# Relative-position products on all 128 rows and columns of TensorE, first-layer scores on 128 rows, and a different POOL list

## The chip, the cores and the metric

The kernel runs on the eight cores of one Trainium2 chip. Each core holds one image of the batch and runs the same program; the cores exchange nothing. The time is device microseconds of the slowest core. In the text PE is TensorE, PEld its weight loads, DVE VectorE, ACT ScalarE, POOL GpSimd, SP the engine that only issues transfers.

## The reference

Two transformer blocks over 16 x 16 tokens of 192 channels, 12 heads of 16, with attention in windows of 14 x 14. The first block rotates queries and keys, the second adds relative-position terms to the scores.

```python
attn = softmax(einsum('bhqd,bhkd->bhqk', q * hd ** (-0.5), k))      # block 1, after apply_rot_embed_cat(q), (k)
...
attn = einsum('bhnd,bhmd->bhnm', q * scale, k)                      # block 2
rel_h = einsum('bnhwc,hkc->bnhwk', rq, Rh)                          # Rh = rel_pos_h[idx], 14 x 14 x 16
rel_w = einsum('bnhwc,wkc->bnhwk', rq, Rw)
attn = softmax(attn + rel_h[..., :, None] + rel_w[..., None, :])
out = einsum('bhnm,bhmd->bhnd', attn, v)
...
h = layer_norm(x)
x = x + gelu(h @ fc1 + b1) @ fc2 + b2
```

## The kernel before

The program is written out by hand: each engine has one list, in the order of the source, and the lists meet at semaphores. `for l in range(LAYERS)` runs over the two blocks; I call l = 0 the first layer and l = 1 the second. The 256 tokens stand in two tiles of 128 and in window order, so that the first 196 (NM) are the large window.

A layer on PE is: transposes of the normalised tokens (L789, L790), queries and keys (`project_qk`, L795 and L796), transposes of the query and key stacks (`transpose_stacks`, L824), scores for the row maxima (`scores`, L893, 12 units of two heads), the transposed scores with the maximum subtracted by a second product (`scores_T`, L924 and L925, 12 heads), probabilities times values (`weighted_values`, L943 and L946), the output transposes (L957, L969), the projection (`project`, L982), then the perceptron (`hidden`, L998, and `down`, L1009). `keep_clock` (L1016) places products of ones between them, so many at each place as the table WARM says.

A query or key stack is 64 (ST) rows a head: the high part, the low part and the mask columns. In the first layer two heads share a stack, one in rows 0 to 63 and one in rows 64 to 127, and a score product takes the 64 rows of its head (`operands`). In the second layer a stack has one head in rows 0 to 63, and the rows from 64 hold the relative terms and, on the key side, the one-hot tables that a transfer (`hot`) puts there.

`relative_products` makes these terms in seven PSUM banks. Its weights are one 32-column (RB) table of `RW`, its moving operand the queries of a row or column of the window, read as [14 columns, 12 heads] or [3 rows, 12 heads]:

```python
mm(o[:, r], RW[:, (first + r) % WS, :], q[:, r], start=r == 0, stop=False)           # L849
last = mm(o[:, :, c::WS, :], RW[:, WS + c, :], q[:, :, c::WS, :], start=False, ...)  # L851
```

ACT (`relative_high`) and DVE (`relative_low`) copy each bank's result to the rows from 64 of `QT`. After it come `project_v` for one tile, `scores`, and `padding_products` (L863, 12 products of 128 x 128 weights with 36 columns).

POOL has the reciprocal deviations (`inverse_deviation`), the mask columns (L755), the `hot` transfer (L759), half of the rotation (`sine_half`, L655), for which DVE waits in `rotated`, and then a list of preparations: scaled projection weights, the split of the perceptron's weights into high and low parts (`split_fc1`, L682 and L686), and the tables of the second layer (`split_tables`, L707 to L717). Its next step that others wait for after the list is the deviation of the first layer's second norm.

`put_stacks` copies the transposed stacks from PSUM (ACT L519, DVE L253): in the first layer whole banks of 128 x 512, one call each, shared out between ACT and DVE by `put_parts`.

Of the kernel before, what the change touches and what calls it, by code (L numbers as in the profile page):

```python
# [17 lines left out]
ALU = mybir.AluOpType  # L18
# [53 lines left out]
def build(nc, d, out):  # L72
    ctx = ExitStack()
    with ctx:
# [9 lines left out]
        def sharing(name, shape, dt):  # L84

            with ExitStack() as other:
# [18 lines left out]
        W1 = each("W1", [P, 2, F])  # L105
        WF = each("WF", [P, 4, F], dt=F32R)
# [5 lines left out]
        RW = sb("RW", [ST, 2 * WS, RB], F32R)  # L112
# [11 lines left out]
        xn = each("xn", [P, 2, C], 2 * LAYERS)  # L124
        XG = each("XG", [P, 2, NT], 2 * LAYERS)
# [3 lines left out]
        QS, KS = sb("QS", [P, 2, NH, ST], F32R), sb("KS", [P, 2, NH, ST], F32R)  # L129
        QT = sb("QT", [P, NH, NT], F32R)  # L130
        KT = sb("KT", [P, NH, NT], F32R)
        QP, KP = QT[:, 0:PAIRS, :], QT[:, PAIRS:NH, :]
# [27 lines left out]
                 "ones", "hot", "rw", "pad")  # L160
        in_ = {n: sem(f"in_{n}") for n in loads}
        (warm, cleared, sine_signed, pads_set, layer_scaled, down_scaled, wf_high, wf_split, rw_high, rw_split,
         pad_high, pad_split, ones_set) = (sem(n) for n in ("warm", "cleared", "sine_signed", "pads_set", "layer_scaled",
                                                  "down_scaled", "wf_high", "wf_split", "rw_high", "rw_split",
                                                  "pad_high", "pad_split", "ones_set"))
# [30 lines left out]
        def put_parts(l, keys, b, act):  # L196

            if l == 0:
                return [None] if ((b + keys) % 2 == 0) == act else []
            if b == N_STACK - 1:
                return [0, 1] if act == (keys == 0) else []
            return [0] if act else [1]
# [42 lines left out]
        def put_bank(l, keys, b, part, copy):  # L249

            src = bank[STACK_BANKS[keys][b]][:].rearrange("p (m t) -> p m t", m=2)
            if part is None:
                return copy((KP if keys else QP)[:, 2 * b:2 * b + 2, :], src)  # L253
# [38 lines left out]
        def _(dve):  # L292
# [156 lines left out]

            def result(l):  # L450
# [16 lines left out]
            for l in range(LAYERS):  # L467
# [27 lines left out]
                for u in range(4 * GROUPS):  # L495
# [6 lines left out]
                    if l and u == 6:  # L502
                        padding_exp_sums()
                normalise(l, 0)
# [137 lines left out]
        def _(pool):  # L642
# [35 lines left out]
            def split_fc1(l):  # L678

                pool.wait_ge(in_[f"wf{l}"], 16)  # L680
                for r in range(2):
                    last = g_.tensor_scalar(WF[l][:, 2 * r, :], W1[l][:, r, :], 1.0, None, ALU.mult)  # L682
                last.then_inc(wf_high, 1)
                pool.wait_ge(wf_high, l + 1)
                for r in range(2):
                    last = g_.tensor_tensor(WF[l][:, 2 * r + 1, :], W1[l][:, r, :], WF[l][:, 2 * r, :].bitcast(F32),  # L686
# [534 lines left out]
```

## Time and profile before

| | us |
|---|---|
| median of 2 timed runs | 134.3 (133.92 to 134.67) |
| profiled execution | 134.35 |
| its span, core 0, the slowest | 132.6 |
| spans of the eight cores | 123.9 to 132.6 |
| around the span | 1.75 |

The span goes from the first to the last instruction of a core; 134.35 less 132.6 leaves 1.75 us outside it. The cores differ by 8.7 us in one execution of one program, which the granted clock of their TensorE has to be read for. The clock has two levels, 1.2 GHz (shown as 0.50) and 2.4 GHz (1.00).

### The profile page before, as it was taken

How to read it: one execution, taken by the hardware profiler on the slowest of the kernel's cores; microseconds unless marked ns; L12 is line 12 of the kernel's file. 1: busy time of each engine (PE TensorE's matmuls, PEld its weight loads, DVE VectorE, ACT ScalarE, POOL GpSimd, SP SyncE). 2: the span in 40 equal slices, each digit the busy share in tenths (PEclk: the TensorE clock that was granted, in tenths of full speed). 3: DMA queues.
4: the chain of work that ended last, by engine and by line, in shares of the span. 5: the costliest groups of instructions: out<-in, count | busy, mean ns of one | idle time of the engine just before them, and what ended most of it. 6: DMA issues, size and time to landing. Idle time of an engine off the chain costs nothing.

```text
span 132.6 us, 2028 instructions; the slowest of 8 cores (123.9 to 132.6 us)
## 1 busy us (share of the span) xinstructions
PE 122.1 (92%) x778; PEld 95.6 (72%) x778; DVE 63.1 (48%) x158; ACT 47.9 (36%) x101; POOL 48.1 (36%) x60
## 2 busy tenths in 40 slices
PE   6679997999999999987998999999999998988992
PEld 6623686676855755966996388988989985776991
DVE  5353699957530103375027389655387412574002
ACT  0070224030653334104562377440134864414330
POOL 0195599999999940051006000000022311060000
PEclk9985569855555555999999999655557999998699
DMA  3899999961000000000000000000000000000001
GB/s 75 210 227 307 313 247 249 283 228 55 0 0 0 2 5 0 0 0 0 5 0 0 2 0 0 5 0 0 0 0 5 2 0 0 5 0 0 0 0 59
DMA packets 3625, 7.57 MB, mean 57 GB/s; under 512 B 352, under 2 KB 2016, under 8 KB 3616
## 3 DMA queue, kind: packets, MB, share of 16 engines
q1 hardware_dynamic: 2464, 5.93, 15.7%
q10 hardware_dynamic: 368, 0.74, 2.9%
q0 software_dynamic: 784, 0.79, 2.8%
q8 instruction: 6, 0.10, 0.3%
q14 instruction: 3, 0.02, 0.1%
HBM read 7.25 MB, written 0.20 MB: 56 GB/s over the span
## 4 chain that ended last, share of the span: by engine, by line
PE 73%; DVE 13%; DMA 4%; ACT 4%; issue 2%; POOL 2%; POOLq 0%; SPq 0%; DVEq 0%; ACTq 0%
PE bank L1016 8%; PE bank L893 6%; PE bank L1009 6%; PE bank L924 6%; PE bank L796 6%; PE bank L998 6%; PE bank L795 5%; PE bank L925 4%; DMA consts<-in_consts 4%; PE bank L943 4%; PE bank L824 3%; PE bank L851 3%; PE bank L849 3%; PE bank L946 2%; PE bank L982 2%
## 5 line engine op out<-in xcount | busy, mean ns | idle before, releaser
L1016 PE MATMUL bank<-ones 128*128 128x128 f32 x158 | 29.2, 335 | 1.0 <-DVE ones L457 1.0
L1016 PEld LDWEIGHTS bank<-ones 128*128 128x128 f32 x158 | 25.5, 239 | 4.8 <-issue 3.7
L580 ACT ACTIVATE PT<-bank 128x452 f32<-128x452 f32 x24 | 12.5, 547 | 13.9 <-PE bank L925 13.8
L395 DVE TENSOR_REDUCE smax<-bank 128x2 f32<-128x392 f32 (+1 forms) x24 | 13.8, 620 | 7.1 <-PE bank L893 7.1
L648 POOL TENSOR_TENSOR rstd<-veps,half 128x1 f32<-128x1 f32 x8 | 4.3, 552 | 31.0 <-DVE veps L308 31.0
L925 PE MATMUL bank<-mT,ONE 64*128 64x196 f32 (+3 forms) x48 | 13.7, 348 | 0.0
L998 PE MATMUL bank<-XH,WF 128*128 128x256 f32 x48 | 10.7, 330 | 1.3 <-DVE XH L443 1.2
L925 PEld LDWEIGHTS bank<-mT,ONE 64*128 64x128 f32 (+1 forms) x48 | 10.8, 264 | 0.0
L415 DVE TENSOR_TENSOR den<-bank,pw 128x8 f32<-128x8 f32 x6 | 1.0, 166 | 18.6 <-PE bank L957 18.5
L998 PEld LDWEIGHTS bank<-XH,WF 128*128 128x128 f32 x48 | 8.2, 214 | 2.0 <-issue 1.5
L1009 PE MATMUL bank<-W,GT 128*128 128x192 f32 x48 | 9.6, 339 | 0.0
L519 ACT ACTIVATE QT<-bank 64x512 fp32r<-64x512 f32 (+4 forms) x14 | 7.4, 558 | 5.7 <-PE bank L851 3.8
L725 POOL TENSOR_TENSOR D<-PREL,Mx 128x48 f32<-128x48 f32 (+1 forms) x2 | 0.9, 486 | 23.4 <-DVE Mx L368 23.4
L638 ACT ACTIVATE GT<-bank,consts 128x256 f32<-128x256 f32 x12 | 5.7, 473 | 9.3 <-PE bank L998 9.1
L454 DVE TENSOR_TENSOR Y<-bank,XB 128x192 f32<-128x192 f32 x4 | 1.4, 358 | 15.7 <-PE bank L1009 15.7
L924 PE MATMUL bank<-QT 64*128 64x196 f32 (+1 forms) x24 | 8.8, 489 | 0.0
L796 PE MATMUL bank<-WQ,XG 64*128 64x384 f32 (+1 forms) x16 | 8.7, 639 | 0.0
L682 POOL TENSOR_SCALAR WF<-W 128x768 fp32r<-128x768 f32 x4 | 8.6, 2151 | 0.3 <-DMA W<-in_w 0.3
L525 ACT ACTIVATE XG<-bank,consts 128x128 f32<-128x128 f32 (+1 forms) x8 | 3.5, 449 | 13.8 <-PE bank L790 13.8
L1009 PEld LDWEIGHTS bank<-W,GT 128*128 128x128 f32 x48 | 8.2, 201 | 0.0
L795 PE MATMUL bank<-WQ,XG 128*128 128x384 f32 (+1 forms) x16 | 7.9, 585 | 0.3 <-ACT XG L525 0.3
L588 ACT ACT_TABLE_LOAD x4 | 5.1, 1283 | 6.6 <-DMA consts<-in_consts 6.5
(118 smaller groups left out, 226.0 us busy)
## 6 DMA issues: line engine op xcount, KB each, us to landing
W<-in_w SPq DMA_DIRECT2D x2, 768.0 KB, 15.7
W<-in_w SPq DMA_DIRECT2D x2, 576.0 KB, 16.9
bias<-in_bias SPq DMA_DIRECT2D x2, 384.0 KB, 14.5
KT<-in_hot POOLq DMA_DIRECT2D x1, 768.0 KB, 17.8
WP<-in_wproj SPq DMA_DIRECT2D x2, 192.0 KB, 13.6
WQ<-in_wqkv ACTq DMA_DIRECT2D x1, 288.0 KB, 4.6
b_qkv<-in_bqkv ACTq DMA_DIRECT2D x1, 288.0 KB, 9.5
WQ<-in_wqkv SPq DMA_DIRECT2D x1, 288.0 KB, 13.0
```

The source lines that it names most:

```text
L395: v.tensor_reduce(smax[t][l][:, i // 2, ODD * (i % 2):ODD * (i % 2) + 2], bank[S_BANKS[u % 3]][:, 0:2 * keys].rearrange("p (h k) -> p h k" ...
L519: return a.activation(dst, src, ACT.Copy)
L580: a.activation(PT[:, h, :], bank[ST_BANKS[h % len(ST_BANKS)]][:, 0:SROW], ACT.Exp).then_inc(p_exp, 1)
L682: last = g_.tensor_scalar(WF[l][:, 2 * r, :], W1[l][:, r, :], 1.0, None, ALU.mult)
L795: mm(o, XG[2 * l][:, 0, tok], WQ0[l][:, cols], start=True, stop=False)
L796: return mm(o, XG[2 * l][0:C1, 1, tok], WQ1[l][:, cols], start=False, stop=True)
L893: last = mm(bank[S_BANKS[u % 3]][:, keys * j:keys * j + keys], q[:, P * t:P * t + P], k[:, 0:keys], start=True, stop=True)
L924: mm(o[:, at:at + queries], k[:, P * c:P * c + P], q[:, 0:queries], start=True, stop=False)
L925: last = mm(o[:, at:at + queries], ONE[rows, j, :], mT[rows, g, 0:queries], start=False, stop=True)
L998: last = mm(o, weights, x, start=n == 0, stop=n == len(steps) - 1)
L1009: last = mm(bank[DOWN_BANK[t]][:, 0:C], GT[:, j, P * t:P * t + P], W2[l][:, j, :], start=j == 0, stop=j == MT - 1)
L1016: mm(bank[k][:, 0:P], ones[:], ones[:], start=True, stop=True)
```

## The change

1. Relative products. `RW` gets 128 rows and a stride over 31 tables; rows 64 to 127 are zero, and `table(n)` hands PE four neighbouring tables as 128 weight columns, of which the first 32 are used. The moving operand has all 128 rows of `QT`, and the output all 128 partitions. The number of products is unchanged.
2. First-layer scores. Keys move to a tensor of their own, `KP`, with one head a slot and zeros in the other head's 64 rows; queries stay in pairs. `scores` and `scores_T` (with `ONE` and `mT`) take all 128 rows. A key bank is now copied in two halves, 64 rows by ACT and 64 by DVE.
3. POOL. New are four memsets and two transfers: `RW` and the high part of the second layer's first perceptron weights come straight from memory in the rounded type, on top of the plain loads that stay. Gone are the rounding of those weights, of `RW`, and two steps of the padding table, one of which becomes an instruction on DVE (`padding_table_low`).
4. Buffers: the low part shares memory with the weights that it is made from, and `xn` and `XG` are used again.

```diff
@@ -104,4 +104,7 @@
         WP = each("WP", [P, 2, C])
-        W1 = each("W1", [P, 2, F])
-        WF = each("WF", [P, 4, F], dt=F32R)
+        W1, WL = [], []
+        for l in range(LAYERS):
+            WL.append(sharing(f"WL{l}", [P, 2, F], F32R))
+            W1.append(sb(f"W1{l}", [P, 2, F]))
+        WH = each("WH", [P, 2, F], dt=F32R)
         W2 = each("W2", [P, MT, C])
@@ -111,3 +114,3 @@
         RWf = sb("RWf", [ST, 2 * WS, RB])
-        RW = sb("RW", [ST, 2 * WS, RB], F32R)
+        RW = sb("RW", [P, 2 * WS + P // RB - 1, RB], F32R)
         PADf = sb("PADf", [P, NH, PW])
@@ -123,4 +126,5 @@
         veps, rstd = each("veps", [P, 2], 2 * LAYERS), each("rstd", [P, 2], 2 * LAYERS)
-        xn = each("xn", [P, 2, C], 2 * LAYERS)
-        XG = each("XG", [P, 2, NT], 2 * LAYERS)
+        xn = each("xn", [P, 2, C], 2) * LAYERS
+        XG = each("XG", [P, 2, NT], 3)
+        XG.append(XG[1])
         XH = each("XH", [P, 2, NT], dt=F32R)
@@ -129,5 +133,6 @@
         QS, KS = sb("QS", [P, 2, NH, ST], F32R), sb("KS", [P, 2, NH, ST], F32R)
+        KP = sb("KP", [P, NH, NT], F32R)
         QT = sb("QT", [P, NH, NT], F32R)
         KT = sb("KT", [P, NH, NT], F32R)
-        QP, KP = QT[:, 0:PAIRS, :], QT[:, PAIRS:NH, :]
+        QP = QT[:, 0:PAIRS, :]
         V = each("V", [P, 2, NH, HD + 1])
...
@@ -201,4 +206,6 @@
 
+            if l == 0 and keys == 0:
+                return [None] if (b % 2 == 0) == act else []
             if l == 0:
-                return [None] if ((b + keys) % 2 == 0) == act else []
+                return [0] if act else [1]
             if b == N_STACK - 1:
@@ -252,3 +259,6 @@
             if part is None:
-                return copy((KP if keys else QP)[:, 2 * b:2 * b + 2, :], src)
+                return copy(QP[:, 2 * b:2 * b + 2, :], src)
+            if l == 0:
+                rows = slice(ST * part, ST * part + ST)
+                return copy(KP[rows, GROUP * b + part:GROUP * b + GROUP:2, :], src[rows])
             return copy((KT if keys else QT)[0:ST, GROUP * b + part:GROUP * b + GROUP:2, :],
@@ -449,2 +459,10 @@
 
+            def padding_table_low():
+
+                dve.wait_ge(in_["consts"], 16)
+                dve.wait_ge(in_["pad"], 16)
+                dve.wait_ge(pad_high, 1)
+                v.scalar_tensor_tensor(PAD[2 * HD:3 * HD], PADf[2 * HD:3 * HD], KSCALE,
+                                       PAD[2 * HD:3 * HD].bitcast(F32), ALU.mult, ALU.subtract).then_inc(pad_split, 1)
+
             def result(l):
@@ -503,2 +521,4 @@
                         padding_exp_sums()
+                if l == 0:
+                    padding_table_low()
                 normalise(l, 0)
@@ -680,9 +700,11 @@
                 pool.wait_ge(in_[f"wf{l}"], 16)
+                if l == 0:
+                    for r in range(2):
+                        last = g_.tensor_scalar(WH[l][:, r, :], W1[l][:, r, :], 1.0, None, ALU.mult)
+                    last.then_inc(wf_high, 1)
+                    pool.wait_ge(wf_high, 1)
+                else:
+                    pool.wait_ge(in_["wh1"], 16)
                 for r in range(2):
-                    last = g_.tensor_scalar(WF[l][:, 2 * r, :], W1[l][:, r, :], 1.0, None, ALU.mult)
-                last.then_inc(wf_high, 1)
-                pool.wait_ge(wf_high, l + 1)
-                for r in range(2):
-                    last = g_.tensor_tensor(WF[l][:, 2 * r + 1, :], W1[l][:, r, :], WF[l][:, 2 * r, :].bitcast(F32),
-                                            ALU.subtract)
+                    last = g_.tensor_tensor(WL[l][:, r, :], W1[l][:, r, :], WH[l][:, r, :].bitcast(F32), ALU.subtract)
                 last.then_inc(wf_split, 1)
@@ -705,6 +727,6 @@
 
+                pool.wait_ge(wf_split, LAYERS)
                 pool.wait_ge(in_["rw"], 16)
-                g_.tensor_scalar(RW[:], RWf[:], 1.0, None, ALU.mult).then_inc(rw_high, 1)
-                pool.wait_ge(rw_high, 1)
-                g_.tensor_tensor(RW[2 * HD:ST], RWf[2 * HD:ST], RW[2 * HD:ST].bitcast(F32), ALU.subtract)\
+                pool.wait_ge(in_["rh"], 16)
+                g_.tensor_tensor(RW[2 * HD:ST, 0:2 * WS], RWf[2 * HD:ST], RW[2 * HD:ST, 0:2 * WS].bitcast(F32), ALU.subtract)\
                     .then_inc(rw_split, 1)
@@ -712,9 +734,3 @@
                 pool.wait_ge(in_["pad"], 16)
-                g_.tensor_scalar(PADf[:], PADf[:], key_scale, None, ALU.mult).then_inc(pad_high, 1)
-                pool.wait_ge(pad_high, 1)
-                g_.tensor_scalar(PAD[:], PADf[:], 1.0, None, ALU.mult).then_inc(pad_high, 1)
-                pool.wait_ge(pad_high, 2)
-                g_.tensor_tensor(PAD[2 * HD:3 * HD], PADf[2 * HD:3 * HD], PAD[2 * HD:3 * HD].bitcast(F32), ALU.subtract)\
-                    .then_inc(pad_split, 1)
-                pool.wait_ge(pad_split, 1)
+                g_.tensor_scalar(PAD[:], PADf[:], key_scale, None, ALU.mult).then_inc(pad_high, 1)
 
@@ -751,2 +767,6 @@
 
+            for odd in range(2):
+                last = g_.memset(KP[ST * odd:ST * odd + ST, 1 - odd:NH:2, :].bitcast(F32), 0.0)
+            last.then_inc(keys_cleared, 1)
+            pool.wait_ge(keys_cleared, 1)
             inverse_deviation(0)
@@ -758,3 +778,9 @@
             pool.wait_ge(pads_set, 1)
+            g_.memset(QT[ST:P, PAIRS:NH, :].bitcast(F32), 0.0).then_inc(rows_cleared, 1)
+            pool.wait_ge(rows_cleared, 1)
+            g_.memset(RW[:].bitcast(F32), 0.0).then_inc(rows_cleared, 1)
+            pool.wait_ge(rows_cleared, 2)
             g_.dma_start(KT[ST:P], d["hot"].unsqueeze(1).broadcast_to([P - ST, NH, NT])).then_inc(in_["hot"], 16)
+            g_.dma_start(RW[0:ST, 0:2 * WS], d["rw"]).then_inc(in_["rh"], 16)
+            g_.dma_start(WH[1][:], d["w11"]).then_inc(in_["wh1"], 16)
             pool.wait_ge(sine_signed, 1)
@@ -827,2 +853,6 @@
 
+            def table(n):
+
+                return RW[:, n:n + P // RB, :].rearrange("p n j -> p (n j)")
+
             def relative_products():
@@ -834,2 +864,3 @@
                 pe.wait_ge(rw_split, 1)
+                pe.wait_ge(rows_cleared, 2)
                 full = N_REL - 2
@@ -844,9 +875,9 @@
                     first = ROWS_A_BANK * b if b < full else 0
-                    o = bank[k][0:RB, 0:NH * n].rearrange("p (r j h) -> p r j h", j=width, h=NH)
-                    q = QT[0:ST, :, at:at + n].rearrange("p h (r j) -> p r j h", j=width)
+                    o = bank[k][:, 0:NH * n].rearrange("p (r j h) -> p r j h", j=width, h=NH)
+                    q = QT[:, :, at:at + n].rearrange("p h (r j) -> p r j h", j=width)
 
                     for r in range(n // width):
-                        mm(o[:, r], RW[:, (first + r) % WS, :], q[:, r], start=r == 0, stop=False)
+                        mm(o[:, r], table((first + r) % WS), q[:, r], start=r == 0, stop=False)
                     for c in range(min(width, WS)):
-                        last = mm(o[:, :, c::WS, :], RW[:, WS + c, :], q[:, :, c::WS, :], start=False,
+                        last = mm(o[:, :, c::WS, :], table(WS + c), q[:, :, c::WS, :], start=False,
                                   stop=c == min(width, WS) - 1)
@@ -867,4 +898,3 @@
                 if l == 0:
-                    rows = slice(ST * (h % 2), ST * (h % 2) + ST)
-                    return QP[rows, h // 2, :], KP[rows, h // 2, :]
+                    return QP[:, h // 2, :], KP[:, h, :]
                 return QT[:, h, :], KT[:, h, :]
@@ -873,2 +903,4 @@
 
+                if l == 0 and i == 0:
+                    pe.wait_ge(keys_cleared, 1)
                 if l == 0:
@@ -920,3 +952,2 @@
                 q, k = operands(l, h)
-                rows = slice(0, P) if l else slice(ODD * (j % 2), ODD * (j % 2) + ST)
                 o = bank[ST_BANKS[h % len(ST_BANKS)]]
@@ -924,3 +955,3 @@
                     mm(o[:, at:at + queries], k[:, P * c:P * c + P], q[:, 0:queries], start=True, stop=False)
-                    last = mm(o[:, at:at + queries], ONE[rows, j, :], mT[rows, g, 0:queries], start=False, stop=True)
+                    last = mm(o[:, at:at + queries], ONE[:, j, :], mT[:, g, 0:queries], start=False, stop=True)
                 last.then_inc(st_mm, 1)
@@ -989,3 +1020,3 @@
                     pe.wait_ge(wf_split, l + 1)
-                w = [WF[l][:, r, P * j:P * j + P] for r in range(4)]
+                w = [(WL if r % 2 else WH)[l][:, r // 2, P * j:P * j + P] for r in range(4)]
                 x0, xl, x1 = XH[l][:, 0, :], XL[l][:], XH[l][:, 1, :]
```

The start of POOL's list in the first layer, before (the first rows are the reciprocal deviation, L755 the mask columns, `PT<-QK` the rotation's sine half):

```order
L648 TENSOR_TENSOR rstd<-veps,half 128x1 x2
L755 TENSOR_SCALAR QS<-consts 128x24x16
L755 TENSOR_SCALAR KS<-consts 128x24x16
L759 DMA KT<-in_hot 64x12x256
L655 TENSOR_TENSOR PT<-QK,consts 128x24x8 x4
L694 TENSOR_TENSOR WP<-WP,bias 128x384
L695 TENSOR_TENSOR bias<-bias 128x384
L669 TENSOR_TENSOR XB<-X,bias 128x192 x2
L682 TENSOR_SCALAR WF<-W 128x768 x2
```

and now:

```order
L769 MEMSET KP 64x6x256 x2
L668 ISA
L668 TENSOR_TENSOR rstd<-veps,half 128x1 x2
L775 TENSOR_SCALAR QS<-consts 128x24x16
L775 TENSOR_SCALAR KS<-consts 128x24x16
L779 MEMSET QT 64x1536
L781 MEMSET RW 128x992
L783 DMA KT<-in_hot 64x12x256
L784 DMA RW<-in_rw 64x896
L785 DMA WH<-in_w 128x1536
L675 TENSOR_TENSOR PT<-QK,consts 128x24x8 x4
L716 TENSOR_TENSOR WP<-WP,bias 128x384
```

Two memsets of `KP` stand ahead of the deviation, two more ahead of the `hot` transfer, and two more transfers between that and the sine half.

PE in the second layer, the last banks of the relative products and what follows, before (the first number of a shape is the weight columns):

```order
L849 MATMUL bank<-QT,RW 32x168 x3
L851 MATMUL bank<-QT,RW 32x3x12 x14
L849 MATMUL bank<-QT,RW 32x168 x2
L851 MATMUL bank<-QT,RW 32x2x12 x14
L849 MATMUL bank<-QT,RW 32x24 x14
L851 MATMUL bank<-QT,RW 32x14x12 x2
L849 MATMUL bank<-QT,RW 32x192 x2
L851 MATMUL bank<-QT,RW 32x2x2x12 x2
L851 MATMUL bank<-QT,RW 32x2x12 x12
L795 MATMUL bank<-WQ,XG 128x192
```

and now:

```order
L880 MATMUL bank<-QT,RW 128x168 x3
L882 MATMUL bank<-QT,RW 128x3x12 x14
L880 MATMUL bank<-QT,RW 128x168 x2
L882 MATMUL bank<-QT,RW 128x2x12 x14
L880 MATMUL bank<-QT,RW 128x24 x14
L882 MATMUL bank<-QT,RW 128x14x12 x2
L880 MATMUL bank<-QT,RW 128x192 x2
L882 MATMUL bank<-QT,RW 128x2x2x12 x2
L882 MATMUL bank<-QT,RW 128x2x12 x12
L821 MATMUL bank<-WQ,XG 128x192
```

The order is the same; every product of the two lines has 128 weight columns in place of 32.

DVE between the first layer's last maxima and its first normalisation, before:

```order
L395 TENSOR_REDUCE smax<-bank 128x2 x4
L403 TENSOR_SCALAR pmax<-smax,consts 128x2x2
L415 TENSOR_TENSOR den<-bank,pw 128x8
L417 RECIPROCAL rden<-den 128x8
L419 TENSOR_TENSOR ON<-bank,rden 128x2x64
L415 TENSOR_TENSOR den<-bank,pw 128x8
L417 RECIPROCAL rden<-den 128x8
```

and now:

```order
L405 TENSOR_REDUCE smax<-bank 128x2 x4
L413 TENSOR_SCALAR pmax<-smax,consts 128x2x2
L465 SCALAR_TENSOR_TENSOR PAD<-PADf,PAD 16x432
L425 TENSOR_TENSOR den<-bank,pw 128x8
L427 RECIPROCAL rden<-den 128x8
L429 TENSOR_TENSOR ON<-bank,rden 128x2x64
L425 TENSOR_TENSOR den<-bank,pw 128x8
L427 RECIPROCAL rden<-den 128x8
```

The low part of the padding table stands in front of the first normalisation, and it waits for `pad_high`, which is the last step of POOL's list.

## Rows read from the trace of the kernel before

**Rows 1.** The page, PE's granted clock in 40 slices, in tenths of full

```profile
PEclk9985569855555555999999999655557999998699
```

**Rows 2.** Cores: span in us and mean granted clock

```profile
core 0: 132.6 us, clock 0.781
...
core 7: 123.9 us, clock 0.876
```

**Rows 3.** Core 0 by stretches: start:end, length, busy us (x instructions) by engine, PEclk, DMA, GB/s

```profile
22.50:30.90 8.40, 8.10 (x35) 5.64 (x35) 6.49 (x11) 1.06 (x3) 8.32 (x5) 0.70 0.80 239
30.90:56.40 25.50, 25.22 (x147) 17.33 (x146) 7.21 (x18) 9.88 (x21) 16.27 (x10) 0.56 0.01 3
80.50:88.30 7.80, 7.80 (x118) 7.09 (x117) 5.24 (x9) 4.11 (x8) 0.00 (x0) 0.72 0.01 2
...
90.10:100.30 10.20, 10.20 (x42) 9.18 (x42) 6.61 (x18) 1.77 (x4) 1.21 (x4) 0.50 0.00 0
100.30:115.80 15.50, 15.15 (x141) 12.18 (x139) 5.85 (x19) 9.57 (x22) 2.61 (x14) 0.98 0.01 3
```

**Rows 4.** Core 7, the same view, its first-layer attention

```profile
22.00:28.60 6.60, 5.97 (x35) 4.33 (x35) 5.58 (x10) 1.06 (x3) 6.25 (x4) 0.98 1.00 258
28.60:44.80 16.20, 15.93 (x147) 11.58 (x146) 5.83 (x19) 9.41 (x21) 12.29 (x6) 1.00 0.11 41
```

**Rows 5.** The chain of waits on core 0: start us, us, engine, line, count

```profile
15.03 0.55 DVE PT L338
...
65.38 0.59 PE bank L998 x5
...
80.54 0.65 PE bank L849 x3
81.18 0.51 PE bank L851 x14
...
84.32 0.73 PE bank L851 x14
...
92.35 2.38 PE bank L863 x12
```

**Rows 6.** Timeline of core 0 in time order, start of the program: start us, us, instruction

```profile
1.03 0.38 DVE L460 MEMSET smax<- 128x384 f32 x1
...
6.05 1.07 POOL L648 TENSOR_TENSOR rstd<-veps,half 128x1 f32<-128x1 f32 x2 [5.62 <-DVE veps L308]
...
9.71 0.96 POOL L759 DMA_DIRECT2D KT<-in_hot  x1 [0.30 <-POOL KS L755]
...
12.12 1.42 POOL L655 TENSOR_TENSOR PT<-QK,consts 128x192 f32<-128x192 f32 x2 [1.45 <-DVE QK L326]
...
20.55 4.33 POOL L682 TENSOR_SCALAR WF<-W 128x768 fp32r<-128x768 f32 x2
20.68 1.57 ACT L519 ACTIVATE QT<-bank 128x512 fp32r<-128x512 f32 x3 [1.33 <-PE bank L824]
```

**Rows 7.** Timeline of core 0, the last part of POOL's list

```profile
31.39 4.22 POOL L682 TENSOR_SCALAR WF<-W 128x768 fp32r<-128x768 f32 x2 [0.26 <-DMA W<-in_w]
35.69 3.58 POOL L686 TENSOR_TENSOR WF<-W,WF 128x768 fp32r<-128x768 f32 x2
39.24 2.45 POOL L707 TENSOR_SCALAR RW<-RWf 64x896 fp32r<-64x896 f32 x1
41.77 2.08 POOL L709 TENSOR_TENSOR RW<-RWf,RW 32x896 fp32r<-32x896 f32 x1
43.95 1.36 POOL L713 TENSOR_SCALAR PADf<-PADf,consts 128x432 f32<-128x432 f32 x1
...
46.77 1.10 POOL L717 TENSOR_TENSOR PAD<-PADf,PAD 16x432 fp32r<-16x432 f32 x1
```

**Rows 8.** Timeline of core 0, two heads' 64-row products of one line

```profile
31.57 0.54 PE L924 MATMUL bank<-QT 64*128 64x196 f32 x2
```

## The prediction for the changed kernel

> **What bounds the kernel now.** The cores come first. One program takes 123.9 us on core 7 and 132.6 us on core 0, and the mean granted clock goes the other way, 0.876 against 0.781 [rows 2]. So the second thing to read is where the clock is low. On core 0 it stands at 1.2 GHz in a long stretch of the first layer and in another of the second [rows 1]. Cut by stage [rows 3], the first is first-layer attention, 22.5 to 56.4 us, at 0.70 and then 0.56; the second begins inside the relative products (80.5 to 88.3, mean 0.72) and lasts through the scores behind them (90.1 to 100.3 at 0.50). PE is busy for nearly all of each stretch, 25.22 of 25.5 us and 10.20 of 10.2, while DVE has 7.21 and 6.61. PE bounds these stages, and its clock sets what they cost.
>
> The view of core 7 says what the first stretch is worth. Its first-layer attention has the same instructions and takes 6.6 and 16.2 us at 0.98 and 1.00 [rows 4], 22.8 us against 33.9 us on core 0. And in core 0's second layer the same work, with 128 rows and with padding terms, holds full clock for 15.5 us from 100.3 [rows 3]. Before the clock fell PE had 64-row scores in the first layer, and 64-row, 32-column products in the second. In the chain 14 relative products take 0.51 us at 81.18 and 0.73 us at 84.32 [rows 5]: the fall came some 3.5 us after they began. A few per cent is what counts here: under about 2% a measurement of this kernel does not tell a change from none.
>
> **First-layer scores on 128 rows: -11.1 us on core 0.** The stretch becomes like the second layer's from 100.3, which is the same sequence on 128 rows and stays at 2.4 GHz [rows 3]. I price it by core 7: 33.9 less 22.8. The products grow no columns, and the weights had 128 columns before. What is lost is that two 64-row products of different heads run at once: the two of L924 together take 0.54 us [rows 8]. That this costs nothing at full clock follows from 16.2 us with pairs on core 7 [rows 4] against 15.5 us without on core 0 [rows 3]. If the clock did not hold, the gain would be none. A rule of the Trainium skill speaks against this part: "TensorE: Matmul & The Clock Gate", Part 3 on packing small matmuls, says that a product of few rows takes as long as one of 128, and that the gain of small ones is that tiles in different row groups run at the same time. The trace agrees on the pairs (0.54 us for two). By that rule alone the stretch would be longer than core 7's; the 15.5 us without pairs say that it is not.
>
> **Key copies: +1.1 us.** ACT put three banks in 1.57 us [rows 6], 0.52 each. Now it has five (two of queries, three half banks of keys; 64 rows cost as many columns as 128), and the second score unit needs the last. Two more are 1.05 us on the path to the first scores. Bounds: 0.5 (the first unit waits for the fourth copy only) and 1.1.
>
> **POOL's start: +1.7 us.** Four memsets and two transfers stand ahead of the sine half. No memset of this size on POOL is in the trace. DVE's takes 0.38 us for 384 elements, 1.0 ns each; POOL's rounding copies take 4.33 us for 2 x 768, 2.8 ns each [rows 6]. I take 1.0, since a memset reads nothing. `KP` (2 x 1536) is then done by 3.5 us, before the deviation is wanted. `QT` and `RW` (1536 and 992) add 2.5 us ahead of the `hot` transfer at 9.71, whose issue took 0.96; the two new issues I price alike at 1.9 us. The sine half starts at 9.71 + 2.5 + 0.96 + 1.9 + 0.1 = 15.2 in place of 12.12, ends at 16.6, and DVE's sum, which began at 15.03 [rows 5], is 1.6 to 1.7 late. Bounds: 0 if the issues are cheap; and at 2.8 ns `KP` lasts to 9.0 us, 3.0 past the deviation's 6.05 [rows 6], and the two others take 4.6 more, in all 1.7 + 3.0 + 4.6 = 9.3 us.
>
> **POOL's list: hidden, but for +1.4 us on DVE.** It loses steps of 4.22, 2.45 and 1.10 us and one of two like the 1.36 [rows 7], 9.1 in all. The list ended at 47.9, with attention lasting to 56.4, so the loss itself gives nothing. It shortens what `padding_table_low` waits for. But the second half of `split_fc1` cannot start before its transfers land: the plain one landed at 31.39 [rows 7], and 1.02 MB more at 239 GB/s [rows 3] adds 4.3 us, so 35.7. Then 3.58 + 2.08 + 1.36 give 42.7 for `pad_high`, 43.2 with DVE's step. The first normalisation would be wanted near 39: the first scores at 22.5 + 2.8, core 7's 6.6 us to the first transposed scores [rows 4], and by my estimate as long again to the first outputs. Queued behind the waiting step are all of DVE's normalisations; PE needs the first only one group later. I take 1.4, bounds 0 and 3.7.
>
> Sum of the first layer: -11.1 + 1.1 + 1.7 + 1.4 = -6.9 us.
>
> **Relative products: +13.2 us.** There are 116: four banks of 3 + 14, one of 2 + 14, two with 14 and 2. Of these 18 move 168 or 192 columns, 98 move 24 to 48. The long ones take 0.65 / 3 = 0.22 us with 32 weight columns [rows 5]; they read strided and I leave them, 3.9 us. The short ones were 0.036 and 0.052 us, and now each needs a 128-column weight load. The nearest row is L863, 128 x 128 weights and 36 columns, 12 in 2.38 us at 1.2 GHz [rows 5]: 0.198 each, four times the 0.052 of 32 columns, so the load sets it. At 2.4 GHz no row has such a pair; the load is under 0.118 (five L998 in 0.59 us [rows 5]), and half of 0.198 is 0.099. The 98 take 9.7 to 11.6 us at full clock, 19.4 at half; the stage 14 (13.6 to 15.5) or 23.3 us.
>
> Which clock? Weight loads back to back did not bring it up: L863 is exactly that, and core 0 stands at 0.50 from 90.1 to 100.3 [rows 3]. The columns that move are as many as before but spread over twice the time. So I expect the fall to come again, after 3.5 us: 25% of the work done, then 75% of 23.3, 17.5, in all 21.0 us against 7.8. The bounds are 18.8 (the fall comes at 7 us) and 23.3 (low from the start). ACT and DVE, one bank behind, hide in it as now. What follows stays at half clock and costs what it did.
>
> The Trainium skill has a price that differs, in the same page under "LDWEIGHTS (loading the stationary operand)": columns divided by 1.2, whatever the clock, 107 ns for 128. L863 with 0.198 disagrees at half clock, and the measurement decides.
>
> **Total.** 134.35 - 6.9 + 13.2 = 140.7 us. The execution is 0.05 above the median of 134.3, so nothing is corrected.
>
> **Rivals.** (1) The clock holds through the relative products, because whole-array products keep it up however short they are; for it, full height and width kept it elsewhere; against it, L863. Then +6.2 there; behind it the value product from 88.3 to 90.1 halves (-0.9), and the 10.2 us to 100.3 become some 8 (DVE's 6.61 busy and its padding chain; core 7 needed 6.6 for the like [rows 4]), -2.2. In all 134.35 - 6.9 + 3.1 = 130.6. This is the side of faster, and it decides at the point where the stage stays at 1.00 beyond its first third. (2) The load of short products costs the same 0.107 at both levels: 98 x 0.107 + 3.9 = 14.4, +6.6, 134.1 us. (3) POOL's memsets run at 2.8 ns: 9.3 us at the start in place of 1.7, 148.3. (4) Zero rows count for nothing, the first layer stays at 1.2 GHz and its 11.1 us are not won: 151.8.
>
> **How the numbers follow.** Forecast 0.62, its own range 137.5 to 144 (the bounds of the stage, -2.2 and +2.3, and about 1 for starts that differ by core); (1) 0.16, (2) 0.03, (3) 0.10, (4) 0.05, others 0.04. From 130.0 to 147.0 the range takes in the forecast, (1) and (2), 0.81. Faster by over 2% is under 131.6: two thirds of (1), 0.11. Within 2% is the rest of (1), (2) and a margin of the forecast, 0.12. Slower 0.77.
>
> **What would show it.** First-layer attention on every core near 24 us at 1.00; the relative products 19 to 23 us with groups of 14 at about 1.5 us and then 2.8 us; POOL's sine half some 3 us later; a wait of DVE's on POOL before its first normalisation. I am wrong if the relative products end within 15 us, if the memsets take over 3 us each, or if the first layer's clock falls with 128 rows.

## The result, and the profile after

The changed kernel takes 145.1 us (median of 11 runs, 144.38 to 147.12) where the kernel before takes 134.6 (median of 10, 133.42 to 138.86). The ratio of the two is 1.081, with a 95% interval of 1.076 to 1.087: slower by 10.5 us. The forecast was 140.7, with a range from 130.0 to 147.0. Medians and ranges here are over all executions of a kernel; in some of them one die runs longer at a lower granted clock, and the ratios leave those out, so a ratio need not be the quotient of two medians. The profiled execution, from which the rows come, took 146.2 us.

Cores first, span and granted clock, three of the eight; they answer to [rows 2]:

```profile
core 0: 144.0 us, clock 0.858
core 1: 138.2 us, clock 0.852
...
core 7: 142.3 us, clock 0.868
```

The page's slices of PE's granted clock on core 0, in tenths, which answer to [rows 1]:

```profile
PEclk9999999999996599999999855555555899999599
```

The mean clock of core 0 rose from 0.781 to 0.858, and its span grew by 11.4 us. A mean hides here what a slice shows: the long low stretch of the first layer is gone, and the one of the second layer has become longer. The same core by stretches, columns as in [rows 3]: first-layer attention, the gap inside it, what follows the gap, the relative products before and after their clock falls, and what comes behind them.

```profile
23.80:53.80 30.00, 22.99 (x180) 18.30 (x180) 13.74 (x29) 10.90 (x25) 15.02 (x8) 0.89 0.35 96
...
41.00:46.60 5.60, 0.01 (x1) 0.04 (x1) 1.26 (x4) 0.38 (x1) 3.78 (x3) 0.77 0.01 1
46.60:50.90 4.30, 4.30 (x27) 2.83 (x28) 1.21 (x5) 1.87 (x3) 0.00 (x0) 0.50 0.02 4
...
77.80:81.60 3.80, 3.80 (x33) 3.80 (x31) 2.30 (x4) 1.61 (x3) 0.00 (x0) 1.00 0.00 0
81.60:100.00 18.40, 18.40 (x88) 18.40 (x88) 3.03 (x5) 2.66 (x6) 0.00 (x0) 0.50 0.00 1
100.00:109.00 9.00, 9.00 (x33) 7.20 (x34) 4.83 (x14) 1.12 (x3) 0.93 (x2) 0.50 0.00 0
109.00:127.30 18.30, 17.95 (x152) 14.88 (x152) 8.24 (x24) 10.68 (x25) 2.90 (x15) 0.91 0.01 2
```

Two things stand out. The relative products last 22.2 us (77.8 to 100.0), 3.8 of them at 2.4 GHz and the rest at 1.2; before, 7.8. And first-layer attention, now at 0.89, still takes 30.0 us on this core (33.9 before), because PE has nothing to do for 5.6 us in the middle, after which its clock is at 0.50 for another 4.3 us. Core 1 has no such gap:

```profile
25.30:48.00 22.70, 21.48 (x180) 17.27 (x180) 12.98 (x29) 10.83 (x25) 11.69 (x7) 1.00 0.34 95
```

By core the stage takes 30.0, 22.7, 25.5, 22.9, 23.6, 29.6, 23.8 and 28.9 us: the three slowest cores, 0, 5 and 7, are those on which it is longest. Core 2 has no gap either, but 6.8 us of its stage are at 0.50.

The relative products in core 0's chain, which answer to [rows 5]:

```profile
78.55 1.47 PE bank L882 x14
80.02 0.62 PE bank L880 x3
80.65 1.82 PE bank L882 x14
82.47 0.77 PE bank L880 x3
83.23 2.86 PE bank L882 x14
...
93.12 2.99 PE bank L880 x14
```

Fourteen short products take 1.47 us at full clock (0.105 each) and 2.86 at half (0.204); three long ones 0.62 and 0.77. The third row is the second group: 1.82 is a quarter of the way from 1.47 to 2.86, so the clock fell when three quarters of it were done. The stretches above put the fall at 81.6 us, 3.8 us after the start of the stage; by core it comes 3.5 to 4.8 us after the first product.

POOL and the two engines that depend on it, core 0's timeline, which answer to [rows 6, 7] (in brackets the idle time before an instruction and what ended it):

```profile
0.72 2.78 POOL L769 MEMSET KP<- 64x1536 f32 x2 [0.29 <-POOLq L1242]
...
9.32 1.37 POOL L779 MEMSET QT<- 64x1536 f32 x1
...
10.75 0.93 POOL L781 MEMSET RW<- 128x992 f32 x1
...
11.99 1.00 POOL L783 DMA_DIRECT2D KT<-in_hot  x1 [0.31 <-POOL RW L781]
...
12.98 0.55 POOL L784 DMA_DIRECT2D RW<-in_rw  x1
13.51 0.61 POOL L785 DMA_DIRECT2D WH<-in_w  x1
...
14.11 1.16 POOL L675 TENSOR_TENSOR PT<-QK,consts 128x192 f32<-128x192 f32 x2
...
22.36 1.55 ACT L539 ACTIVATE KP<-bank 64x512 fp32r<-64x512 f32 x3
...
37.74 3.62 POOL L709 TENSOR_TENSOR WL<-W,WH 128x768 fp32r<-128x768 f32 x2 [5.87 <-DMA WH<-in_w]
...
43.60 1.36 POOL L735 TENSOR_SCALAR PAD<-PADf,consts 128x432 fp32r<-128x432 f32 x1
45.09 0.60 DVE L465 SCALAR_TENSOR_TENSOR PAD<-PADf,PAD 16x432 fp32r<-16x432 f32 x1 [10.57 <-POOL PAD L735]
...
46.59 0.66 PE L988 MATMUL bank<-consts,OT 128*128 128x128 f32 x2 [5.80 <-DVE ON L429]
```

The rows are one chain: POOL waits 5.87 us for the transfer of `WH`, so `PAD` ends at 44.96; DVE, free since 34.5, waits 10.57 us for it with all its normalisations queued behind; PE runs dry at 40.8 and waits 5.80. That is the price of an instruction of 0.6 us, whose own result nobody needs before the second layer.

### The profile page after: what moved, and what is told of

The parts are those of the page before. It is cut to its first block, busy times and chain, and to the rows that moved or that the text cites. A ratio compares the mean times of both kernels' runs of the same rounds, so it can differ in the third digit from the quotient of the medians.

```text
span 144.0 us, 2037 instructions; the slowest of 8 cores (137.7 to 144.0 us)
## 1 busy us (share of the span) xinstructions
PE 127.0 (88%) x778; PEld 106.2 (74%) x778; DVE 63.9 (44%) x160; ACT 48.8 (34%) x103; POOL 45.1 (31%) x61
## 4 chain that ended last, share of the span: by engine, by line
PE 56%; DMA 20%; POOL 10%; DVE 8%; issue 3%; POOLq 0%; ACT 0%; DVEq 0%
DMA WH<-in_w 17%; PE bank L882 11%; PE bank L1040 6%; PE bank L1029 6%; PE bank L880 5%; PE bank L1047 5%; PE bank L925 4%; DMA X<-in_x 3%; PE bank L822 2%; POOL rstd L668 2%; PE bank L955 2%; PE bank L850 2%; PE bank L821 2%; PE bank L956 2%; PE bank L1013 2%
## 5 line engine op out<-in xcount | busy, mean ns | idle before, releaser
L1047 PE MATMUL bank<-ones 128*128 128x128 f32 x158 | 27.3, 321 | 1.0 <-DVE ones L475 1.0
L1047 PEld LDWEIGHTS bank<-ones 128*128 128x128 f32 x158 | 24.3, 230 | 3.6 <-issue 2.5
L882 PEld LDWEIGHTS bank<-QT,RW 128*128 128x128 f32 x86 | 16.8, 294 | 0.0
L882 PE MATMUL bank<-QT,RW 128*128 128x36 f32 (+3 forms) x86 | 16.5, 338 | 0.0
L956 PE MATMUL bank<-mT,ONE 128*128 128x196 f32 (+1 forms) x48 | 12.3, 280 | 0.0
L371 DVE TENSOR_TENSOR QT<-bank,QT 32x504 fp32r<-32x504 f32 (+2 forms) x7 | 4.3, 608 | 17.3 <-ACT QT L539 17.3
L1029 PE MATMUL bank<-XH,WH 128*128 128x256 f32 x24 | 8.4, 354 | 1.3 <-DVE XH L453 1.2
L956 PEld LDWEIGHTS bank<-mT,ONE 128*128 128x128 f32 x48 | 9.3, 194 | 0.0
L709 POOL TENSOR_TENSOR WL<-W,WH 128x768 fp32r<-128x768 f32 x4 | 7.2, 1822 | 6.0 <-DMA WH<-in_w 5.9
L988 PE MATMUL bank<-consts,OT 128*128 128x128 f32 x12 | 3.0, 342 | 5.8 <-DVE ON L429 5.8
## 6 DMA issues: line engine op xcount, KB each, us to landing
WH<-in_w POOLq DMA_DIRECT2D x1, 768.0 KB, 24.1
```

What stands on the lines that cost most here:

```text
L709: last = g_.tensor_tensor(WL[l][:, r, :], W1[l][:, r, :], WH[l][:, r, :].bitcast(F32), ALU.subtract)
L882: last = mm(o[:, :, c::WS, :], table(WS + c), q[:, :, c::WS, :], start=False, stop=c == min(width, WS) - 1)
L956: last = mm(o[:, at:at + queries], ONE[:, j, :], mT[:, g, 0:queries], start=False, stop=True)
L1029: last = mm(o, weights, x, start=n == 0, stop=n == len(steps) - 1)
L1047: mm(bank[k][:, 0:P], ones[:], ones[:], start=True, stop=True)
```

## The experiments

All are edits of the changed kernel. Ratios are to the kernel before, with 95% intervals.

**pad_late.** DVE's padding step goes behind the first layer's normalisations.

```diff
-                if l == 0:
-                    padding_table_low()
                 normalise(l, 0)
...
                 split_tokens(l)
+                if l == 0:
+                    padding_table_low()
                 result(l)
```

> The changed kernel with one step moved: DVE's low part of the padding table stands behind the first layer's split tokens, no longer ahead of the first normalisation; nothing else differs. The wait theory (DVE, queued behind POOL's list and its transfer, holds up the first layer on the slow cores: 10.57 us idle on DVE and PE without work from about 41 to 46 us): first-layer attention falls from 30.1 us on core 0 to about 24.5, and the total from 145.1 to 140.5 (139 to 142). Rival, the wait is hidden behind PE's own work or the late weights take its place at the first perceptron: 144 to 145.

Measured: 141.2 us (141.06 to 141.62), ratio 1.044 (1.040 to 1.049). First-layer attention of core 0, and the step:

```profile
25.20:48.00 22.80, 21.16 (x180) 17.14 (x180) 13.24 (x28) 10.95 (x25) 15.08 (x8) 1.00 0.47 106
```

```profile
42.47 1.37 POOL L735 TENSOR_SCALAR PAD<-PADf,consts 128x432 fp32r<-128x432 f32 x1
...
53.35 0.60 DVE L465 SCALAR_TENSOR_TENSOR PAD<-PADf,PAD 16x432 fp32r<-16x432 f32 x1
```

`PAD` still ends at 43.8 us, but nobody waits for it, and the stage takes 22.8 us at 1.00 in place of 30.0. On this core the wait was worth 7.2 us, 5.6 of them without work and the rest at the low clock behind it. The kernel wins 3.9, since cores on which PE had hardly waited (core 1, 138.2 us before the edit and 138.9 after; DVE had waited 5.5 us there, PE never over 0.8) then set the end.

**rel_64x32.** The relative products as before the change, with 64 rows and 32 weight columns; nothing else.

```diff
-                return RW[:, n:n + P // RB, :].rearrange("p n j -> p (n j)")
+                return RW[0:ST, n:n + 1, :].rearrange("p n j -> p (n j)")
...
-                    o = bank[k][:, 0:NH * n].rearrange("p (r j h) -> p r j h", j=width, h=NH)
-                    q = QT[:, :, at:at + n].rearrange("p h (r j) -> p r j h", j=width)
+                    o = bank[k][0:32, 0:NH * n].rearrange("p (r j h) -> p r j h", j=width, h=NH)
+                    q = QT[0:ST, :, at:at + n].rearrange("p h (r j) -> p r j h", j=width)
```

> The changed kernel with the relative products as before, 64 rows and 32 columns (first 64 rows of the table and of the queries). Theory (the 128-column weight load sets the stage): the stage falls from about 22 to 7.8 us, the total by 14.2 to 131 (130 to 132), with the clock falling inside the stage as before. Rival, part of the loss in the second layer is from later transfers or from POOL: 133 or more.

**rel_128x32.** All 128 rows, 32 columns: the first slice is `RW[:, n:n + 1, :]` and `q` keeps its 128 rows.

> The changed kernel with 128 rows but 32 weight columns in the relative products. Theory: rows cost nothing and the load of 32 columns is short, so the stage takes 7.8 us as with 64 rows and the total is 131. Rival A, the 128 rows are what costs: about 145. Rival B, 128 rows are enough to hold the clock through the stage and the scores behind it: stage 7.2 us, the 12 us behind it about 8.5, total near 127.

**rel_64x128.** 64 rows, 128 columns: `RW[0:ST, n:n + 4, :]`, `q` from `QT[0:ST]`, `o` on 128 partitions.

> The changed kernel with 64 rows but 128 weight columns in the relative products. Theory: the load counts by its columns alone, short products 0.21 us at the low clock, the stage 21 to 23 us and the total 145, no different from the changed kernel. Rival, the load goes by rows times columns or can be hidden when only half the rows are in use: the stage near 14 us, the total near 137.

| rows x columns | us | ratio | relative stage, us |
|---|---|---|---|
| 64 x 32 | 131.5 (130.46 to 132.63) | 0.968 (0.951 to 0.985) | 7.8 |
| 128 x 32 | 129.0 (128.83 to 131.28) | 0.954 (0.947 to 0.960) | 6.7 |
| 64 x 128 | 145.8 (144.52 to 147.4) | 1.073 (1.062 to 1.085) | 21.5 to 22.7 |
| 128 x 128 (the change) | 145.1 | 1.081 (1.076 to 1.087) | 21.5 to 22.3 |

The stage, and the rest of the attention behind it, on core 1 with 64 x 32:

```profile
76.30:84.20 7.90, 7.90 (x118) 7.20 (x117) 5.30 (x9) 4.20 (x8) 0.00 (x0) 0.69 0.01 2
76.30:111.50 35.20, 34.85 (x301) 29.34 (x300) 18.33 (x46) 16.03 (x35) 3.83 (x17) 0.76 0.01 2
```

and with 128 x 32:

```profile
76.40:83.10 6.70, 6.70 (x119) 5.87 (x117) 5.11 (x9) 4.32 (x8) 0.00 (x0) 1.00 0.01 2
...
76.40:108.60 32.20, 31.38 (x302) 25.93 (x300) 18.43 (x46) 16.24 (x35) 3.82 (x17) 0.89 0.01 2
```

The stage with 64 x 128, core 5, and a group of 14 in its chain:

```profile
77.20:99.50 22.30, 22.30 (x118) 22.26 (x116) 5.31 (x9) 4.21 (x8) 0.00 (x0) 0.58 0.00 1
```

```profile
83.09 2.86 PE bank L882 x14
```

64 x 32 and 64 x 128 came out as expected. The columns alone make the stage long: with 64 rows it is 22.3 us on core 5 too, and weight loads fill it (22.26 busy). The rows do something else, and only with few columns: the products keep 1.00 for the whole stage, on all eight cores, instead of 0.69 (0.69 to 0.81 by core), and the attention as a whole is 3 us shorter. That was rival B of the expectation for 128 x 32; its theory, 7.8 us and 131, missed. The total is 129.0 and not B's 127, since the clock still falls behind the stage, on every core, for 3.4 to 10.2 us. The intervals of the first two ratios overlap; it is the stage, alike on every core, that tells them apart, and the pair of late kernels below. So the change had put two edits together of which one wins 2.5 us and the other costs 16.

**late_128x64.** pad_late with 64 columns, a step between: `RW[:, n:n + 2, :]`, `o` on 64 partitions.

> pad_late with 64 weight columns in the relative products in place of 128; rows stay at 128. If the short product is priced by its load, and the load by columns and clock, it takes 0.107 us at 1.2 GHz and 0.056 at 2.4. If the clock holds as with 32 columns, the stage is 98 x 0.056 + 3.9 = 9.4 us and the kernel about 128 us; if it falls some 4 us after the start as with 128 columns, 4 + 2 x 5.4 = 14.8 us and about 133. I expect the second, 130 to 135. The rival, a load price that does not go by columns, gives the 21 us stage and 141.

Measured: 132.5 us (131.82 to 132.86), ratio 0.988 (0.981 to 0.995). The stage on core 0, and groups of 14 and 3 in its chain:

```profile
72.70:84.10 11.40, 11.40 (x118) 11.20 (x118) 5.41 (x9) 4.36 (x8) 0.00 (x0) 0.72 0.01 1
```

```profile
73.48 0.78 PE bank L882 x14
74.26 0.56 PE bank L880 x3
...
76.95 0.57 PE bank L880 x3
77.52 1.19 PE bank L882 x14
79.13 1.41 PE bank L882 x14
```

The short product is 0.056 us at full clock and 0.101 at half, half of what 128 columns cost at either level, as expected. The clock held for some 5 us, longer than the 4 I had expected, and behind it not everything doubled: the long products went from 0.19 us each only to 0.21 (two in 0.42). So the stage was 11.4 us in place of 14.8. The total lies within the expected 130 to 135 all the same, and in part by luck: core 6, the slowest of the profiled execution, spent 27.2 us in first-layer attention, at 0.81, where core 0 spent 21.9 at 1.00.

**late_scores64.** pad_late, with the first layer's scores on 64 rows again.

```diff
-                    return QP[:, h // 2, :], KP[:, h, :]
+                    rows = slice(ST * (h % 2), ST * (h % 2) + ST)
+                    return QP[rows, h // 2, :], KP[rows, h, :]
...
+                rows = slice(0, P) if l else slice(ODD * (j % 2), ODD * (j % 2) + ST)
...
-                    last = mm(o[:, at:at + queries], ONE[:, j, :], mT[:, g, 0:queries], start=False, stop=True)
+                    last = mm(o[:, at:at + queries], ONE[rows, j, :], mT[rows, g, 0:queries], start=False, stop=True)
```

> pad_late (141.2 us) with one more edit: the first layer's scores and transposed scores take 64 rows again (two heads in different rows at once), everything else as it was, keys in their own tensor too. My theory, rows in use hold the clock: on several cores first-layer attention falls to 1.2 GHz as in the kernel before and takes 30 to 34 us instead of 23 to 26, and the kernel about 148 us (145 to 151). The rival, that the fall in the first layer had another cause (the start, transfers), gives 23 to 26 us at full clock again and 141 us.

Measured: 153.3 us (151.41 to 157.63), ratio 1.139 (1.124 to 1.155). First-layer attention on core 3 and on core 6:

```profile
26.50:60.20 33.70, 33.33 (x180) 23.17 (x180) 12.01 (x28) 11.01 (x25) 11.18 (x6) 0.59 0.24 69
```

```profile
23.60:46.30 22.70, 21.96 (x180) 16.05 (x180) 11.97 (x28) 10.59 (x25) 13.62 (x8) 1.00 0.54 150
```

and on core 3 of pad_late:

```profile
25.70:49.60 23.90, 21.57 (x180) 17.25 (x180) 14.16 (x28) 10.90 (x25) 11.79 (x7) 1.00 0.33 60
```

Seven cores lose the clock with 64 rows, as expected, core 2 for 6.8 us only and the six others for 17.1 to 30.8; the loss is larger than I had put it (12.1 us over pad_late, not 7): on cores 4 and 7 the stage takes 35.3 us, in place of 23.8 and 25.3 in pad_late. Core 6 happened to keep 2.4 GHz and takes 22.7 us with pairs of products running together, against 22.8 without pairs on core 0 of pad_late. At equal clock, running two heads at once is worth nothing here, as far as this one core tells. By the Trainium skill, "TensorE: Matmul & The Clock Gate", Part 3 on packing small matmuls, products in different row groups run at the same time; [rows 8] agrees, and this stage does not get shorter by it.

**no_wh.** The changed kernel without the transfer of `WH`: POOL rounds those weights itself; DVE's step stays where the change put it.

```diff
-                if l == 0:
...
-                else:
-                    pool.wait_ge(in_["wh1"], 16)
...
-            g_.dma_start(WH[1][:], d["w11"]).then_inc(in_["wh1"], 16)
```

> The changed kernel without the transfer of WH: POOL rounds the second layer's first perceptron weights itself, as before the change; DVE's padding step stands where the change put it. Which one makes DVE's wait long? If it is the transfer that POOL waits for (WH landed at 37.7 us on core 0), pad_high comes some 2 us earlier and the kernel takes 142 to 143 us. If the list is bound from its start, POOL is free of the down weights at 33.3 us in pad_late, and 33.3 + 4.33 + 3.62 + 2.08 + 1.37 = 44.7, which is where pad_high ends with the transfer: 145 us, no change. I expect the second, 144 to 146, by the sum; the profile's naming of the transfer as releaser speaks for the first.

Measured: 146.5 us (144.58 to 151.33), ratio 1.095 (1.076 to 1.115): no faster than the change. POOL's list on core 0:

```profile
28.91 2.62 POOL L720 TENSOR_TENSOR W<-W,bias 128x1152 f32<-128x1152 f32 x1
33.04 4.23 POOL L702 TENSOR_SCALAR WH<-W 128x768 fp32r<-128x768 f32 x2 [1.52 <-DMA W<-in_w]
37.36 3.63 POOL L706 TENSOR_TENSOR WL<-W,WH 128x768 fp32r<-128x768 f32 x2
...
43.26 1.36 POOL L732 TENSOR_SCALAR PAD<-PADf,consts 128x432 fp32r<-128x432 f32 x1
```

`PAD` ends at 44.6 us; with the transfer it was 44.96. By core it ends at 42.5 to 44.8, against 40.9 to 45.0. My sum for that (44.7) came out by another road: POOL was free at 31.5, not 33.3, and then waited for the plain weights until 33.04. So the transfer that the profile names as the releaser, with 17% of the chain, is not what one has to remove. Without it another path ends as late. What has to go is the wait.

**late_64x32 and late_128x32.** The late padding step, and 32 columns on 64 or on 128 rows: the two edits taken together.

> Relative products with 128 rows but 32 weight columns, and DVE's padding step behind the first layer's normalisations, as in pad_late. If the two costs found so far are separate and add up, rel_128x32's 129.0 us loses the wait of DVE's, worth 3.9 us in pad_late: 125 us, 123.5 to 127, with first-layer attention at 22 to 26 us on every core and the relative stage near 6.7 us. The rival is that the wait only hid another one (or that the clock now falls somewhere else): then it stays near 129.

> Relative products on 64 rows and 32 weight columns as before the change, the first layer's scores on 128 rows, and DVE's padding step late. If wait and relative products are independent terms, rel_64x32's 131.5 us loses the 3.9 to 4.3 us that the wait was worth in the other two pairs: 127.5 us, 126 to 129. Against late_128x32 (124.7) it then shows again what the rows alone are worth in the relative stage, some 2.5 to 3 us. The rival, that the wait's price hangs on what follows, gives 130 or more.

Measured: late_128x32 124.7 us (123.78 to 127.9), ratio 0.929 (0.922 to 0.937); late_64x32 127.0 us (126.57 to 128.53), ratio 0.955 (0.939 to 0.971). The wait is worth 4.3 and 4.5 us in these two pairs, and 3.9 between the change and pad_late; the rows are worth 2.3 us here and 2.5 without the late step. The terms add up. What late_128x32 does to the stage, on its slowest core, in the chain:

```profile
76.36 0.51 PE bank L882 x14
...
79.49 0.50 PE bank L882 x14
...
81.97 0.47 PE bank L882 x14
...
85.24 1.26 PE bank L894 x12
```

No group slows down, and the padding products behind (L894) take 1.26 us, where they took 2.38 before [rows 5].

**tidy3_128x32.** late_128x32, with the memsets of `QT` and `RW` and the two new transfers behind the sine halves; the lines are moved as they were (the waits between them too), and POOL's own wait for the sine half is new.

```diff
-            g_.memset(QT[ST:P, PAIRS:NH, :].bitcast(F32), 0.0).then_inc(rows_cleared, 1)
...
-            g_.memset(RW[:].bitcast(F32), 0.0).then_inc(rows_cleared, 1)
...
             g_.dma_start(KT[ST:P], d["hot"].unsqueeze(1).broadcast_to([P - ST, NH, NT])).then_inc(in_["hot"], 16)
-            g_.dma_start(RW[0:ST, 0:2 * WS], d["rw"]).then_inc(in_["rh"], 16)
-            g_.dma_start(WH[1][:], d["w11"]).then_inc(in_["wh1"], 16)
             pool.wait_ge(sine_signed, 1)
             sine_half(0)
             sine_half(1)
+            pool.wait_ge(sin_done, 4)
+            g_.memset(QT[ST:P, PAIRS:NH, :].bitcast(F32), 0.0).then_inc(rows_cleared, 1)
...
+            g_.memset(RW[:].bitcast(F32), 0.0).then_inc(rows_cleared, 1)
...
+            g_.dma_start(RW[0:ST, 0:2 * WS], d["rw"]).then_inc(in_["rh"], 16)
+            g_.dma_start(WH[1][:], d["w11"]).then_inc(in_["wh1"], 16)
             scale_projection()
```

> late_128x32 with POOL's start put in another order: the memsets of QT and RW and the two new transfers stand behind the rotation's sine halves instead of ahead of them. By the forecast's step on POOL's start the sine half comes 3 us earlier and the first scores 1.5 to 2 us: 123 us where late_128x32 has 124.7. The rival: other waits end there just as late (DVE's own half of the rotation, the projections), or the later transfer of WH makes POOL's list late for others: no gain, 124.5 to 126.

Measured: 122.3 us (120.98 to 123.17), ratio 0.910 (0.897 to 0.922). No run of it was as slow as the fastest of late_128x32, though the intervals of the ratios just touch. POOL on core 1:

```profile
10.07 0.99 POOL L779 DMA_DIRECT2D KT<-in_hot  x1 [0.31 <-POOL KS L775]
...
12.72 1.43 POOL L675 TENSOR_TENSOR PT<-QK,consts 128x192 f32<-128x192 f32 x2 [1.66 <-DVE QK L336]
```

The `hot` transfer goes out 1.0 us earlier than on core 1 of the change (8.3 to 10.9 us by core, against 11.1 to 12.7), and the sine half waits for DVE's `QK` instead of DVE for POOL. The first scores start at 17.5 to 23.7 us by core; with the memsets in front no core of late_128x32 came below 23.5, and no core of any kernel with them below 22.2. This version beats both kernels, by 9% the one before.

## Why the prediction was right, and where it was not

**The sum.** On core 0 the span grew by 11.4 us. To the end of first-layer attention it is 2.6 us ahead (53.8 against 56.4), from there to the relative products as before (24.0 and 24.1), 14.2 longer from their start to the projection's end (49.5 against 35.3), and as before behind it (16.7 and 16.8). The forecast had -6.9 and +13.2. The forecast's own range was 137.5 to 144; 145.1 lies above it, and inside the stated 130 to 147 because that was drawn wide enough for the rivals. The kernel lost 10.5 us where 6.3 were forecast, and most of what is missing is one term, the wait.

**First-layer scores, -11.1: right, on core 0 with its size.** pad_late has 22.8 us for the stage on core 0, the value I took from core 7 [rows 4], and late_scores64 loses the clock again on seven of eight cores. Rival 4, that zero rows count for nothing, is out twice: in late_scores64, and in the relative stage, where 64 rows that are zero in the weights lift 0.69 to 1.00. But core 0 was among the worst before. Over the eight cores the stage takes 31.0 us on average before and 23.9 in pad_late, a gain of 7.1. And 128 rows do not rule a fall out: cores 2 and 7 of pad_late still have 0.50 for 10.2 and 6.9 us near the start of the stage, PE busy throughout, here core 2:

```profile
25.10:35.30 10.20, 10.20 (x40) 8.41 (x40) 5.80 (x11) 1.87 (x5) 7.40 (x5) 0.50 0.91 282
```

What the first layer's part is worth to the kernel, late_64x32 shows, which has neither the wait nor the wide relative products: 127.0 us against 134.4, 7.4 less, where -11.1, +1.1 and +1.7 make 8.3.

**Key copies and POOL's start, +2.8 together: measured +1.3 on core 0** (first scores at 23.8 against 22.5), and +2.7 in pad_late (25.2), which has the same start. The key copies of 64 rows take as long as whole ones, 1.55 us for three. The memset rate was right (1.37 us for 1536 elements, 0.9 ns each; rival 3 is out), the issues of the two new transfers cost 0.55 and 0.61 instead of 0.96, and the sine half starts at 14.11, not 15.2. What I had not seen, having priced core 0 alone, is that cores start differently: before, the first scores came at 18.7 us on cores 1 and 5, where POOL's sine half had hardly waited for DVE (0.15 and 0.06 us), and now they come at 25.3 and 24.3 there, 6.6 and 5.6 later; none does better than 23.8. tidy3_128x32 gives that back on half of the cores (17.5 to 20.8).

**DVE's wait for POOL's list, +1.4 with bounds 0 and 3.7: the term that was mis-sized.** It was 7.2 us on core 0 and 3.9 to 4.5 us of the kernel. Three things were wrong in it. `WH` landed near 37.7 and not 35.7 (33.6 to 37.7 by core, so the forecast had the middle, and the late cores set the time); its low part, `RW` and `PAD` follow at once, as I had put it, and end at 44.96 in place of 42.7. PE was out of work at 40.8, so the cover that I gave it, one group more, was too much. And I counted idle time only, while PE comes back from an idle stretch of 5.6 us at 0.50, for 4.3 us. On core 0 the terms now add up: -11.1 + 1.3 + 7.2 = -2.6. The forecast would have been 143 to 144 with 4 to 4.5 in that place.

**Relative products, +13.2: right in mechanism, 1 us short.** The load sets the short product (0.204 us at half clock, 0.198 forecast), rel_64x128 shows that columns alone do it, and the clock falls 3.8 us after the start, where the forecast had 3.5. The stage is 22.2 us, not 21.0. All at full clock it would be 98 x 0.105 + 3.9 = 14.2 us, of which 3.8 are 27%; all at half clock it is 98 x 0.204 + 18 x 0.257 = 24.6 us, where I had 23.3, since I had left the long products at their full-clock price (three take 0.77 at half clock). The sum 3.8 + 0.73 x 24.6 = 21.8 is then the stage within 0.4. The Trainium skill's rule, "TensorE: Matmul & The Clock Gate", "LDWEIGHTS (loading the stationary operand)", columns divided by 1.2, 107 ns for 128, meets the measured 0.105 us at 2.4 GHz; at 1.2 GHz the trace has 0.204, and there the measurement decides. So rival 2 is out.

**The clock in the stage.** Rival 1, whole-array products hold it however short, is wrong for 128 columns on all eight cores, and its premise is half right: with 128 rows and 32 columns it holds through the stage. I gave as the reason for the fall that the columns that move are spread over twice the time. That 128 x 32, which moves the same columns sooner, stays at 1.00 agrees with it; 64 x 32 moves them as soon and falls, so rows have a part too. What the chip counts was not isolated, and stays open.

## What to carry to other kernels

Before growing a small product to the whole array, separate its two sides: rows, even of zeros, cost no time here and kept the clock up in the relative stage, while weight columns were paid for at every load: with 36 moving columns a product took 0.036 us with 32 weight columns, 0.056 with 64 and 0.105 with 128, at full clock. A step moved to another engine is priced by the queue behind its wait, with the clock that PE comes back with, and goes behind the last thing that someone needs. And when the chain names a transfer, ask what ends second before removing it.

## What the runs showed of the hardware

- The relative products on 128 rows, 64 of them zero in the weights, ran at 1.00 on all eight cores, and on 64 rows at 0.69 to 0.81 (32 weight columns). First-layer attention on 128 rows, 64 of them zero in the keys, ran at 1.00 on six cores and at 0.81 and 0.87 on two (pad_late), and on 64 rows at 0.57 to 0.87 on seven cores and 1.00 on one (late_scores64).
- A product of 128 weight columns and 36 moving columns takes 0.105 us at 2.4 GHz and 0.204 at 1.2, with 64 or 128 rows alike (2.86 us for 14 in both); 64 columns take 0.056 and 0.101. With 32 columns it is 0.036 and 0.052 us, less than a factor of two apart.
- A POOL memset writes one element in 0.9 ns a partition (1.37 us for 1536), a third of its rounding copy's 2.8 [rows 6].
- After 5.6 us without work PE ran at 0.50 for its next 4.3 us.
